# Cross-attention: each head's three product terms on 64 array rows, two heads of a pair side by side

## The chip, the cores and the metric

The kernel runs on all 8 cores of one Trainium2 chip, one batch element per core, with no exchange between cores. The time is that of the device, in microseconds, for the slowest core.

## What is computed

For each of 8 batch elements, `query` is 512x256 and `key_value` 512x256, with 16 heads of 16 dimensions:

```python
qkv_q = query @ Wq.T + bq          # and K, V from key_value
scores = jnp.einsum('bhqd,bhkd->bhqk', Q, K) / np.sqrt(16)
attn = jax.nn.softmax(scores, axis=-1)
context = jnp.einsum('bhqk,bhkd->bhqd', attn, V)
x = context.reshape(B, Sq, 256) @ W_o.T + b_o + query
return (x - mu) / jnp.sqrt(var + 1e-5) * ln_gamma + ln_beta
```

All of it is in float32.

## The kernel before

The code writes the instructions of each engine by hand, in order, with semaphores between them; nothing is scheduled by a planner. Matmuls that need more than one pass's precision split each operand into a rounded part ("high", type float32r) and the rest, and add three products: high by high, rest by high, high by rest.

Projections (L302 to L314): Q and K are projected in two blocks of 8 heads, with heads' dimensions on the partitions and 512 positions along them. ScalarE reads each result and writes its high part (`high_part`, L497), VectorE its rest (`rest_part`, L558), into `q_parts` and `k_parts`. V is projected in four row tiles (`project_v`, L316), the last of them between score calls 1 and 2.

Stacks: heads are taken in 4 groups of 4, that is 2 pairs of heads. So that one matmul adds all three products of the scores, the three terms are stacked on the partitions by DMA (`term`, L204): 32 rows per term (two heads of 16 dimensions), 96 rows in all. Each group has 6 transfers of 128 KB from SBUF to SBUF; SP issues four of them (`stack_group`, L237) and POOL two (L791). The rows of both heads of a pair stand in the same stack, so a head's scores need the other head's query rows to be zero: the queries land in `q_pairs`, and VectorE (`split_heads`, L564; for half of group 0, ScalarE, L519 to L522) multiplies them by a column of ones and zeros into `q_stack`, once per head of the pair. From group 2 on, SP and POOL wait with a group's transfers for `heads_split` of two groups before, since `q_pairs` has two buffers.

The attention loop (L438 to L448) has 16 steps, one for each group and tile of 128 keys. A step has two score calls (`score`, L334), each of two heads by 512 queries into one of three ring slots of two PSUM banks, and one `attend` (L361), which multiplies the probabilities of four heads by the values, on four strips of 32 array columns, one per head. ScalarE takes one exponential per score call over both banks of a slot (L530). In the last group the steps go by halves of the queries instead, with four heads by 256 queries per score call. `score(s)` waits for the exponential of three calls before, and `attend(n)` for the probabilities of its step. When the loop ends, VectorE divides and transposes, TensorE multiplies by W_o and adds the residual, ScalarE takes the squares, POOL the inverse root, VectorE the scale, and SP stores (L401 to L423, L504, L784, L707 to L726).

On POOL, the order is: a small fill, the load of `qk_bias`, a fill of `v_ones` (L805), the stack transfers of groups 0 to 3, the addition of the output bias to the residual (L810), the roots. On SP: the loads of weights and inputs, stacks 0 and 1, further loads, stack 2, loads, stack 3, loads.

Of the kernel before, what the change touches and what calls it, by code (L numbers as in the profile page):

```python
# [23 lines left out]
B, S, D, HEADS = 8, 512, 256, 16  # L24
# [14 lines left out]
TERMS = 3  # L39
PAIR_ROWS = 2 * DK  # L40
STACK = TERMS * PAIR_ROWS
K_TERMS = (0, 1, 0)
# [35 lines left out]
def cross_attention(nc, x_t, ctx_t, x_rows, w_qk, w_v, w_o, qk_bias_in, v_bias_in, o_bias_in, gamma_in, beta_in,  # L78
                    consts_in, out):
    with ExitStack() as stack:  # L80
# [6 lines left out]
        def sem(name):  # L87
# [4 lines left out]
        ident, head_sum = consts[:, 0:P], consts[:, P:P + PAIRS]  # L92
        qk_bias = sb("qk_bias", [P, 4 + 2])
        v_bias = sb("v_bias", [P, 2 * D])
# [15 lines left out]
        q_parts = sb("q_parts", [P, BLOCKS, 2, S], F32R)  # L110
        k_stack = sb("k_stack", [STACK, PAIRS, S], F32R)
        q_pairs = sb("q_pairs", [STACK, 2, SLOTS, S], F32R)
        q_stack = sb("q_stack", [STACK, 2, PAIRS, S], F32R)
        v_ones = sb("v_ones", [P, T, HEADS, 2 * DK])
# [45 lines left out]
        residual_loaded, consts_loaded = sem("residual_loaded"), sem("consts_loaded")  # L160
        warm_ready, ones_ready, power_ready = sem("warm_ready"), sem("ones_ready"), sem("power_ready")
        projected, v_projected = sem("projected"), sem("v_projected")
        part_high, part_rest = sem("part_high"), sem("part_rest")
        k_stacked, k_stacked_pool, q_stacked, q_stacked_pool, heads_split = [
            [sem(f"{n}_{g}") for g in range(GROUPS)]
            for n in ("k_stacked", "k_stacked_pool", "q_stacked", "q_stacked_pool", "heads_split")]
        v_ready = sem("v_ready")
# [36 lines left out]
        def term(g, t, of_q):  # L204

            rows, b, first = slice(t * PAIR_ROWS, (t + 1) * PAIR_ROWS), g // BLOCKS, g % BLOCKS * GROUP_ROWS
            if of_q:
                pairs, part = q_pairs[rows, g % 2], q_parts[first:first + GROUP_ROWS, b, Q_TERMS[t], :]
            else:
                pairs = k_stack[rows, g * SLOTS:(g + 1) * SLOTS, :]  # L210
                part = k_parts[first:first + GROUP_ROWS, b, K_TERMS[t], :]
            return pairs.bitcast(F32), part.bitcast(F32)

        def head_of_pairs(g, half):

            pairs = slice(g * SLOTS, (g + 1) * SLOTS)
            return q_stack[:, half, pairs], q_pairs[:, g % 2], qk_bias[0:STACK, 4 + half:5 + half]

# [14 lines left out]
        def _(sp):  # L233
# [3 lines left out]
            def stack_group(g):  # L237

                b = g // BLOCKS
                if g >= 2:  # L240
                    sp.wait_ge(heads_split[g - 2], 2)
                if g % BLOCKS == 0:
                    sp.wait_ge(part_high, (Q0, Q1)[b] + 1)
                for t in Q_BY_SP:
                    if g % BLOCKS == 0 and Q_TERMS[t]:
                        sp.wait_ge(part_rest, (Q0, Q1)[b] + 1)
                    sp.dma_start(*term(g, t, True)).then_inc(q_stacked[g], 16)
                if g % BLOCKS == 0:
                    sp.wait_ge(part_high, (K0, K1)[b] + 1)
                for t in K_BY_SP:  # L250
                    if g % BLOCKS == 0 and K_TERMS[t]:
                        sp.wait_ge(part_rest, (K0, K1)[b] + 1)
                    sp.dma_start(*term(g, t, False)).then_inc(k_stacked[g], 16)
# [39 lines left out]
        def _(pe):  # L293
# [40 lines left out]
            def score(s):  # L334

                if s % (2 * T) == 0:

                    g = s // (2 * T)
                    pe.wait_ge(k_stacked[g], 16 * len(K_BY_SP))
                    pe.wait_ge(k_stacked_pool[g], 16 * len(K_BY_POOL))  # L340
                    pe.wait_ge(heads_split[g], 2)
                if s == 2:
                    pe.wait_ge(part_rest, Q1 + 1)
                elif s >= RING:

                    pe.wait_ge(probs_ready, s - RING + 1)
                if s < 2 * LAST:
                    n, part = divmod(s, 2)
                    g, kt = divmod(n, T)
                    heads, q0, q1 = (GROUP * g + 2 * part, GROUP * g + 2 * part + 1), 0, S  # L350
                else:
                    half, kt = part_of_last(s)
                    heads, q0, q1 = range(HEADS - GROUP, HEADS), half * S // 2, (half + 1) * S // 2
                for i, head in enumerate(heads):
                    bank, col = divmod(i * (q1 - q0), S)
                    last = nc.tensor.matmul(scores[:, s % RING, bank, col:col + q1 - q0],  # L356
                                            k_stack[:, head // 2, kt * P:(kt + 1) * P],
                                            q_stack[:, head % 2, head // 2, q0:q1], start=True, stop=True)
                last.then_inc(scores_ready, 1)

            def attend(n):  # L361
# [15 lines left out]
                else:  # L377
                    for part in range(2):
# [6 lines left out]
                        for j in range(GROUP):  # L385
                            pair, col = divmod(j * S // 2, S)
                            last = nc.tensor.matmul(  # L387
                                context_bank(g, q0, q1)[LANES * j:LANES * (j + 1)], v_ones[:, kt, GROUP * g + j, :],
                                probs[:, n % PROBS, 2 * part + pair, col:col + S // 2], start=kt == 0, stop=kt == T - 1)
                last.then_inc(probs_used, 1)  # L390
# [65 lines left out]
            with pe.If(flag == 0):  # L456
                i = 0
                for g in range(GROUPS):
                    for j in range(GROUP):
                        pair, half = divmod(GROUP * g + j, 2)  # L460
                        for t in range(T):
# [3 lines left out]
                            if i >= 2:  # L465
                                pe.wait_ge(row_probs_ready, i - 1)
                            nc.tensor.matmul(score_bank, q_stack[:, half, pair, t * P:(t + 1) * P], k_stack[:, pair],
                                             start=True, stop=True).then_inc(row_scores, 1)
                            pe.wait_ge(row_probs_ready, i + 1)
# [21 lines left out]
        def _(act):  # L491
# [26 lines left out]

            out_q, in_q, mark = head_of_pairs(0, 0)  # L519
            act.wait_ge(q_stacked[0], 16 * len(Q_BY_SP))  # L520
            act.wait_ge(q_stacked_pool[0], 16 * len(Q_BY_POOL))
            nc.scalar.activation(out_q, in_q.bitcast(F32), ACT.Copy, scale=mark).then_inc(heads_split[0], 1)  # L522
            high_part(Q1)
# [23 lines left out]
        def _(dve):  # L547
# [10 lines left out]
            def rest_part(n):  # L558
# [3 lines left out]
                                               ALU.subtract).then_inc(part_rest, 1)  # L562

            def split_heads(g, halves):  # L564

                dve.wait_ge(q_stacked[g], 16 * len(Q_BY_SP))
                dve.wait_ge(q_stacked_pool[g], 16 * len(Q_BY_POOL))
                for half in halves:
                    out_q, in_q, mark = head_of_pairs(g, half)
                    nc.vector.tensor_scalar(out_q, in_q.bitcast(F32), mark, None, ALU.mult).then_inc(heads_split[g], 1)  # L570

# [168 lines left out]
            rest_part(K1)  # L740
            split_heads(0, (1,))
            rest_part(Q1)
            add_v_bias(0)
            add_v_bias(1)
            split_heads(1, (0, 1))
            find_peaks()
            compare_bound()
            split_heads(2, (0, 1))
            centre_weights()
            normalize_group(0, 0)  # L750
            split_heads(3, (0, 1))
            centre_residual()
# [30 lines left out]
        def _(pool):  # L783
# [7 lines left out]
            def stack_group(g):  # L791

                b = g // BLOCKS
                if g >= 2:
                    pool.wait_ge(heads_split[g - 2], 2)
                for terms, n, of_q, done in ((Q_BY_POOL, (Q0, Q1)[b], True, q_stacked_pool),
                                             (K_BY_POOL, (K0, K1)[b], False, k_stacked_pool)):
                    if g % BLOCKS == 0:
                        pool.wait_ge(part_high, n + 1)
                    for t in terms:  # L800
                        pool.dma_start(*term(g, t, of_q)).then_inc(done[g], 16)  # L801

            nc.gpsimd.memset(minus_half[:], -0.5).then_inc(power_ready, 1)
            pool.dma_start(qk_bias[:], qk_bias_in).then_inc(qk_bias_loaded, 16)
            nc.gpsimd.memset(v_ones[:, :, :, DK:2 * DK], 1.0).then_inc(ones_ready, 1)  # L805
            for g in range(GROUPS):
# [16 lines left out]
def build():  # L823
    nc = bass.Bass("TRN2", target_bir_lowering=False)

    def given(name, shape):
# [3 lines left out]
            given("w_qk", (P, 4, C, P)), given("w_v", (P, C, D)), given("w_o", (P, C, D)),  # L830
            given("qk_bias_in", (P, 4 + 2)), given("v_bias_in", (2 * D,)), given("o_bias_in", (D,)),
            given("gamma_in", (D,)), given("beta_in", (D,)), given("consts_in", (P, P + PAIRS))]
# [43 lines left out]
```

## Time and profile before

| | |
|---|---|
| median of 3 runs | 68.67 us (68.61 to 69.19) |
| span of the profiled execution, slowest of 8 cores | 67.0 us |
| span of its fastest core | 64.3 us |
| busy share of the span: TensorE, ScalarE, VectorE, POOL | 79%, 60%, 57%, 16% |
| time of 32 exponentials (L530) | 30.8 us busy |
| 80 score matmuls (L356) | 19.3 us busy |

All rows are from core 0, the slowest. Times are microseconds from the start of its span unless marked ns. PE is TensorE's matmuls, PEld its weight loads, DVE VectorE, ACT ScalarE, SP SyncE, and a name with q is that engine's sequencer. A matmul's duration includes its way through the array, so matmuls overlap and their starts tell more than their durations. A granted clock of 1.00 is 2.4 GHz, 0.5 is 1.2 GHz. The profile's time for one execution is its span; the timed runs also contain what lies around it.

### The profile page before, as it was taken

How to read it: one execution, taken by the hardware profiler on the slowest of the kernel's cores; microseconds unless marked ns; L12 is line 12 of the kernel's file. 1: busy time of each engine (PE TensorE's matmuls, PEld its weight loads, DVE VectorE, ACT ScalarE, POOL GpSimd, SP SyncE). 2: the span in 40 equal slices, each digit the busy share in tenths (PEclk: the TensorE clock that was granted, in tenths of full speed). 3: DMA queues.
4: the chain of work that ended last, by engine and by line, in shares of the span. 5: the costliest groups of instructions: out<-in, count | busy, mean ns of one | idle time of the engine just before them, and what ended most of it. 6: DMA issues, size and time to landing. Idle time of an engine off the chain costs nothing.

```text
span 67.0 us, 1174 instructions; the slowest of 8 cores (64.3 to 67.0 us)
## 1 busy us (share of the span) xinstructions
PE 52.7 (79%) x327; PEld 29.1 (43%) x327; DVE 38.4 (57%) x89; ACT 40.5 (60%) x52; POOL 11.0 (16%) x20
## 2 busy tenths in 40 slices
PE   0897105999976999999999999999999999970000
PEld 0314004876855724452444324444476558940000
DVE  2064005958934499219899998988261265587000
ACT  0000079529451999998888988889888960540000
POOL 2900000035415006000292000000000000363000
PEclk9999996589999999999999999999999999999995
DMA  0676998028999999899961000000000000015230
GB/s 0 204 43 161 267 345 216 17 59 196 229 205 235 201 278 221 82 308 203 205 175 46 0 0 0 0 10 0 0 0 0 0 0 0 0 20 153 91 88 10
DMA packets 4571, 7.15 MB, mean 107 GB/s; under 512 B 720, under 2 KB 2256, under 8 KB 4560
## 3 DMA queue, kind: packets, MB, share of 16 engines
q1 hardware_dynamic: 4144, 5.97, 36.9%
q0 software_dynamic: 416, 1.05, 7.3%
q8 instruction: 5, 0.08, 0.7%
q14 instruction: 6, 0.05, 0.3%
HBM read 3.35 MB, written 0.52 MB: 58 GB/s over the span
## 4 chain that ended last, share of the span: by engine, by line
PE 64%; DMA 16%; issue 3%; ACT 3%; DVE 2%; SPq 1%; POOL 1%; ACTq 1%; DVEq 0%; POOLq 0%
PE scores L356 27%; PE pv L374 18%; DMA xT<-x_t 10%; DMA k_stack<-k_parts 6%; PE pv L387 6%; PE scores L312 6%; PE scores L414 2%; PE scores L407 2%; SPq L235 1%; DVE k_parts L561 1%; PE pv L326 1%; ACT k_parts L502 1%; ACT xT_hi L495 1%; POOL rstd L788 1%; PE pv L407 1%
## 5 line engine op out<-in xcount | busy, mean ns | idle before, releaser
L530 ACT ACTIVATE probs<-scores 128x1024 f32<-128x1024 f32 x32 | 30.8, 1026 | 4.7 <-PE scores L356 4.6
L356 PE MATMUL scores<-q_stack,k_stack 96*128 96x512 f32 (+1 forms) x80 | 19.3, 369 | 1.2 <-DMA k_stack<-k_parts 1.1
L356 PEld LDWEIGHTS scores<-q_stack,k_stack 96*128 96x128 f32 x80 | 12.2, 188 | 12.9 <-issue 11.8
L374 PE MATMUL pv<-probs,v_ones 128*32 128x512 f32 x96 | 12.8, 604 | 0.0
L495 ACT ACT_TABLE_LOAD x1 | 1.3, 1283 | 8.7 <-DMA xT<-x_t 8.7
L788 POOL TENSOR_TENSOR rstd<-var,minus_half 128x1 f32<-128x1 f32 x4 | 2.2, 558 | 23.3 <-ACT squares L508 23.3
L612 DVE STREAM_TRANSPOSE turned<-pv 128x512 f32<-128x512 f32 (+1 forms) x5 | 3.0, 605 | 4.9 <-PE pv L387 3.4
L312 PE MATMUL scores<-xT_hi,qk_w_hi 128*128 128x512 f32 x4 | 2.4, 598 | 4.1 <-ACT xT_hi L495 3.8
L801 POOL DMA_DIRECT2D q_pairs<-q_parts x4 | 2.2, 542 | 17.3 <-ACT q_parts L502 13.0
L570 DVE TENSOR_SCALAR q_stack<-q_pairs,qk_bias 96x1024 fp32r<-96x1024 f32 x7 | 5.0, 744 | 0.0
L428 PE MATMUL pv<-warm 128*128 128x512 bf16 x7 | 3.1, 624 | 1.9 <-DVE warm L728 1.9
L556 DVE TENSOR_TENSOR xT_lo<-xT,xT_hi 128x512 fp32r<-128x512 f32 x2 | 1.4, 692 | 4.9 <-ACT xT_hi L495 4.8
L387 PE MATMUL pv<-probs,v_ones 128*32 128x256 f32 x64 | 4.1, 385 | 0.0
L810 POOL TENSOR_TENSOR residual<-residual,o_bias 128x1024 f32<-128x1024 f32 x1 | 2.5, 2537 | 6.7 <-DMA residual<-x_rows 6.7
L374 PEld LDWEIGHTS pv<-probs,v_ones 128*32 128x32 f32 x96 | 1.9, 108 | 3.9 <-issue 3.7
L312 PEld LDWEIGHTS scores<-xT_hi,qk_w_hi 128*128 128x128 f32 x4 | 0.9, 237 | 6.0 <-issue 5.9
L577 DVE TENSOR_TENSOR v_ones<-pv,v_bias 128x512 f32<-128x512 f32 x2 | 1.4, 686 | 2.0 <-PE pv L326 2.0
L670 DVE SCALAR_TENSOR_TENSOR o_w_lo<-o_w,o_w_mean,o_w_hi 128x256 fp32r<-128x256 f32 x1 | 2.4, 2427 | 0.1
L801 POOL DMA_DIRECT2D k_stack<-k_parts x4 | 2.1, 534 | 1.5 <-ACT k_parts L502 1.5
L326 PE MATMUL pv<-v_w_hi,cT_hi 128*128 128x256 f32 x8 | 2.3, 292 | 0.0
L387 PEld LDWEIGHTS pv<-probs,v_ones 128*32 128x32 f32 x64 | 1.7, 109 | 1.4 <-issue 0.3
L428 PEld LDWEIGHTS pv<-warm 128*128 128x128 bf16 x7 | 0.9, 135 | 3.2 <-issue 3.2
(91 smaller groups left out, 76.1 us busy)
## 6 DMA issues: line engine op xcount, KB each, us to landing
q_pairs<-q_parts SPq DMA_DIRECT2D x8, 128.0 KB, 4.6
k_stack<-k_parts SPq DMA_DIRECT2D x8, 128.0 KB, 4.5
qk_w<-w_qk SPq DMA_DIRECT2D x4, 128.0 KB, 6.9
xT<-x_t SPq DMA_DIRECT2D x2, 256.0 KB, 4.9
cT<-ctx_t SPq DMA_DIRECT2D x2, 256.0 KB, 7.5
q_pairs<-q_parts POOLq DMA_DIRECT2D x4, 128.0 KB, 3.6
k_stack<-k_parts POOLq DMA_DIRECT2D x4, 128.0 KB, 4.1
residual<-x_rows SPq DMA_DIRECT2D x1, 512.0 KB, 7.9
```

Source lines behind the costliest of these rows:

```text
L312: last = nc.tensor.matmul(qk_bank[n], weight_parts[w][:, n, c], data_parts[d][:, c], start=i == 0, stop=i == C * TERMS - 1)
L326: last = nc.tensor.matmul(bank, lhs, rhs, start=start, stop=stop)
L356: last = nc.tensor.matmul(scores[:, s % RING, bank, col:col + q1 - q0], k_stack[:, head // 2, kt * P:(kt + 1) * P], q_stack[:, head % 2, h ...
L374: last = nc.tensor.matmul(pv[LANES * j:LANES * (j + 1), g % 2, :], v_ones[:, kt, GROUP * g + j, :], probs[:, n % PROBS, j, :], start=kt == ...
L387: last = nc.tensor.matmul(context_bank(g, q0, q1)[LANES * j:LANES * (j + 1)], v_ones[:, kt, GROUP * g + j, :], probs[:, n % PROBS, 2 * par ...
L428: nc.tensor.matmul(pv[:, 0, :], warm[:, 0:P], warm[:], start=True, stop=True)
L530: nc.scalar.activation(probs[:, n % PROBS, 2 * part:2 * part + 2, :], scores[:, s % RING], ACT.Exp, scale=SCORE_SCALE).then_inc(probs_read ...
L570: nc.vector.tensor_scalar(out_q, in_q.bitcast(F32), mark, None, ALU.mult).then_inc(heads_split[g], 1)
L612: nc.vector.transpose(turned[:, b0:b1].rearrange("p n r -> p (n r)"), context_bank(g, b0 * LANES, b1 * LANES)).then_inc(pv_copied, 1)
L788: nc.gpsimd.tensor_tensor(rstd[:, t:t + 1], var[:, t:t + 1], minus_half[:], ALU.pow).then_inc(rstd_ready, 1)
L801: pool.dma_start(*term(g, t, of_q)).then_inc(done[g], 16)
L810: nc.gpsimd.tensor_tensor(residual[:], residual[:], o_bias[:].unsqueeze(1).to_broadcast([P, T, D]), ALU.add).then_inc(bias_added, 1)
```

## The change

Each head now has 64 partitions of its own in both stacks, with the three terms of a dimension on three neighbouring rows and a fourth row left zero. The two heads of a pair use rows 0 to 63 and 64 to 127, and a score matmul takes one half. Their outputs go to two banks: the bank is the head's place in its pair (in the last group too, and the read of the probabilities follows). The masked queries, `q_pairs`, `split_heads`, ScalarE's part of it, the marks and the `heads_split` waits are gone. The unused rows must be zero, so POOL clears both stacks whole, in eight pieces, ahead of the transfers, and SP and POOL wait for a group's two pieces before they issue its transfers. TensorE waits for the query transfers themselves.

```diff
+HALF = P // 2
+ROWS_OF_A_DIM = HALF // DK
...
-        k_stack = sb("k_stack", [STACK, PAIRS, S], F32R)
-        q_pairs = sb("q_pairs", [STACK, 2, SLOTS, S], F32R)
-        q_stack = sb("q_stack", [STACK, 2, PAIRS, S], F32R)
+        k_stack = sb("k_stack", [P, PAIRS, S], F32R)
+        q_stack = sb("q_stack", [P, PAIRS, S], F32R)
...
+            b, first = g // BLOCKS, g % BLOCKS * GROUP_ROWS
+            stacks, parts, which = (q_stack, q_parts, Q_TERMS[t]) if of_q else (k_stack, k_parts, K_TERMS[t])
+            tile = stacks[t::ROWS_OF_A_DIM, g * SLOTS:(g + 1) * SLOTS, :]
+            return tile.bitcast(F32), parts[first:first + GROUP_ROWS, b, which, :].bitcast(F32)
+
+        def rows_of(head):
+
+            return slice(head % 2 * HALF, (head % 2 + 1) * HALF)
...
-                if g >= 2:
-                    sp.wait_ge(heads_split[g - 2], 2)
+                sp.wait_ge(stacks_cleared, 2 * g + 2)
...
-                    pe.wait_ge(heads_split[g], 2)
+                    pe.wait_ge(q_stacked[g], 16 * len(Q_BY_SP))
+                    pe.wait_ge(q_stacked_pool[g], 16 * len(Q_BY_POOL))
...
-                    bank, col = divmod(i * (q1 - q0), S)
+                    bank, col = i % 2, i // 2 * (q1 - q0)
                     last = nc.tensor.matmul(scores[:, s % RING, bank, col:col + q1 - q0],
-                                            k_stack[:, head // 2, kt * P:(kt + 1) * P],
-                                            q_stack[:, head % 2, head // 2, q0:q1], start=True, stop=True)
+                                            k_stack[rows_of(head), head // 2, kt * P:(kt + 1) * P],
+                                            q_stack[rows_of(head), head // 2, q0:q1], start=True, stop=True)
...
-            out_q, in_q, mark = head_of_pairs(0, 0)
-            act.wait_ge(q_stacked[0], 16 * len(Q_BY_SP))
-            act.wait_ge(q_stacked_pool[0], 16 * len(Q_BY_POOL))
-            nc.scalar.activation(out_q, in_q.bitcast(F32), ACT.Copy, scale=mark).then_inc(heads_split[0], 1)
...
-            split_heads(0, (1,))
...
-            split_heads(1, (0, 1))
...
-            split_heads(2, (0, 1))
...
-            split_heads(3, (0, 1))
...
-                if g >= 2:
-                    pool.wait_ge(heads_split[g - 2], 2)
+                pool.wait_ge(stacks_cleared, 2 * g + 2)
...
-            nc.gpsimd.memset(v_ones[:, :, :, DK:2 * DK], 1.0).then_inc(ones_ready, 1)
+
+            for g in range(GROUPS):
+                pairs = slice(g * SLOTS, (g + 1) * SLOTS)
+                nc.gpsimd.memset(q_stack[:, pairs].bitcast(F32), 0.0).then_inc(stacks_cleared, 1)
+                nc.gpsimd.memset(k_stack[:, pairs].bitcast(F32), 0.0).then_inc(stacks_cleared, 1)
+                if g == 0:
+                    nc.gpsimd.memset(v_ones[:, :, :, DK:2 * DK], 1.0).then_inc(ones_ready, 1)
```

## Rows read from the trace of the kernel before

**Rows 1.** The page's head and its busy times, as shares of the span.

```profile
span 67.0 us, 1174 instructions; the slowest of 8 cores (64.3 to 67.0 us)
PE 52.7 (79%) x327; PEld 29.1 (43%) x327; DVE 38.4 (57%) x89; ACT 40.5 (60%) x52; POOL 11.0 (16%) x20
```

**Rows 2.** The chain that ended last, in order: start, us, what.

```profile
16.22 4.19 DMA k_stack<-k_parts
...
20.77 1.17 PE scores L356 x4
...
38.15 1.12 PE scores L356 x4
39.27 0.99 PE pv L374 x8
...
53.72 1.90 PE pv L387 x32
```

**Rows 3.** Waits: engine and line <- releaser: us in total, times, longest.

```profile
ACT probs L530 <- PE scores L356: 4.6, 13, 2.2
...
PE scores L356 <- DMA k_stack<-k_parts: 1.1, 1, 1.1
```

**Rows 4.** Timeline of ScalarE: start, us, operation, count [idle before].

```profile
21.56 6.52 ACT L530 ACTIVATE probs<-scores 128x1024 f32<-128x1024 f32 x7 [2.21 <-PE scores L356]
...
53.82 1.02 ACT L530 ACTIVATE probs<-scores 128x1024 f32<-128x1024 f32 x1 [0.20 <-PE scores L356]
```

**Rows 5.** Stretches: busy us; then granted clock, DMA share, GB/s (third: ScalarE alone).

```profile
17.00:21.00 4.00, 2.85 (x21) 2.48 (x20) 2.75 (x5) 1.72 (x2) 1.51 (x3) 1.00 0.98 221
...
57.00:61.00 4.00, 2.90 (x20) 2.40 (x18) 3.14 (x8) 1.85 (x8) 2.06 (x4) 1.00 0.10 26
...
22.50:27.90 5.40, 5.40 (x7) 1.00 1.05 204
```

**Rows 6.** Timeline of TensorE in one step, and a score block of the last group.

```profile
37.08 0.64 PE L374 MATMUL pv<-probs,v_ones 128*32 128x512 f32 x4
37.08 0.14 PEld L374 LDWEIGHTS pv<-probs,v_ones 128*32 128x32 f32 x5 [0.37 <-issue]
38.08 0.50 PE L356 MATMUL scores<-q_stack,k_stack 96*128 96x512 f32 x1
38.41 0.63 PE L356 MATMUL scores<-q_stack,k_stack 96*128 96x512 f32 x2
38.87 0.40 PE L356 MATMUL scores<-q_stack,k_stack 96*128 96x512 f32 x1
39.20 0.62 PE L374 MATMUL pv<-probs,v_ones 128*32 128x512 f32 x2
...
48.70 1.21 PE L356 MATMUL scores<-q_stack,k_stack 96*128 96x256 f32 x8
```

**Rows 7.** Timeline of POOL, VectorE, ScalarE around fills and splits; L570 is a group.

```profile
2.35 0.97 POOL L805 MEMSET v_ones<- 128x1024 f32 x1
4.70 0.43 DVE L551 CAST xT_hi<-xT 128x512 fp32r<-128x512 f32 x1 [0.22 <-DMA xT<-x_t]
10.78 0.76 PE L312 MATMUL scores<-xT_hi,qk_w_hi 128*128 128x512 f32 x1 [3.77 <-ACT xT_hi L495]
13.81 0.56 POOL L801 DMA_DIRECT2D q_pairs<-q_parts  x1 [10.49 <-ACT q_parts L502]
17.62 1.16 ACT L522 ACTIVATE q_stack<-q_pairs,qk_bias 96x1024 fp32r<-96x1024 f32 x1 [0.93 <-DMA q_pairs<-q_parts]
33.08 2.54 POOL L810 TENSOR_TENSOR residual<-residual,o_bias 128x1024 f32<-128x1024 f32 x1 [6.69 <-DMA residual<-x_rows]
33.48 2.43 DVE L670 SCALAR_TENSOR_TENSOR o_w_lo<-o_w,o_w_mean,o_w_hi 128x256 fp32r<-128x256 f32 x1
...
L570 DVE TENSOR_SCALAR q_stack<-q_pairs,qk_bias 96x1024 fp32r<-96x1024 f32 x7 | 5.0, 744 | 0.0
```

**Rows 8.** Transfers into `k_stack`: us from issue to landing, all twelve.

```profile
DMA to landing us min/median/max: 2.7/4.3/8.9
```

More of the change, by code:

```diff
@@ L39 @@
 TERMS = 3
-PAIR_ROWS = 2 * DK
-STACK = TERMS * PAIR_ROWS
+HALF = P // 2
+ROWS_OF_A_DIM = HALF // DK
 K_TERMS = (0, 1, 0)
@@ L92, in cross_attention @@
         ident, head_sum = consts[:, 0:P], consts[:, P:P + PAIRS]
-        qk_bias = sb("qk_bias", [P, 4 + 2])
+        qk_bias = sb("qk_bias", [P, 4])
         v_bias = sb("v_bias", [P, 2 * D])
@@ L161, in cross_attention @@
         warm_ready, ones_ready, power_ready = sem("warm_ready"), sem("ones_ready"), sem("power_ready")
+        stacks_cleared = sem("stacks_cleared")
         projected, v_projected = sem("projected"), sem("v_projected")
         part_high, part_rest = sem("part_high"), sem("part_rest")
-        k_stacked, k_stacked_pool, q_stacked, q_stacked_pool, heads_split = [
+        k_stacked, k_stacked_pool, q_stacked, q_stacked_pool = [
             [sem(f"{n}_{g}") for g in range(GROUPS)]
-            for n in ("k_stacked", "k_stacked_pool", "q_stacked", "q_stacked_pool", "heads_split")]
+            for n in ("k_stacked", "k_stacked_pool", "q_stacked", "q_stacked_pool")]
         v_ready = sem("v_ready")
@@ L204, in term @@
         def term(g, t, of_q):
[L206 to L217, printed above, removed]
+            b, first = g // BLOCKS, g % BLOCKS * GROUP_ROWS
[4 more added lines that the diff above has]
+            return slice(head % 2 * HALF, (head % 2 + 1) * HALF)
         def context_bank(g, q0, q1):
@@ L385, in attend @@
                         for j in range(GROUP):
-                            pair, col = divmod(j * S // 2, S)
+                            bank, col = j % 2, j // 2 * S // 2
                             last = nc.tensor.matmul(
                                 context_bank(g, q0, q1)[LANES * j:LANES * (j + 1)], v_ones[:, kt, GROUP * g + j, :],
-                                probs[:, n % PROBS, 2 * part + pair, col:col + S // 2], start=kt == 0, stop=kt == T - 1)
+                                probs[:, n % PROBS, 2 * part + bank, col:col + S // 2], start=kt == 0, stop=kt == T - 1)
                 last.then_inc(probs_used, 1)
@@ L459, in _ @@
                     for j in range(GROUP):
-                        pair, half = divmod(GROUP * g + j, 2)
+                        head = GROUP * g + j
                         for t in range(T):
@@ L466, in _ @@
                                 pe.wait_ge(row_probs_ready, i - 1)
-                            nc.tensor.matmul(score_bank, q_stack[:, half, pair, t * P:(t + 1) * P], k_stack[:, pair],
-                                             start=True, stop=True).then_inc(row_scores, 1)
+                            nc.tensor.matmul(score_bank, q_stack[rows_of(head), head // 2, t * P:(t + 1) * P],
+                                             k_stack[rows_of(head), head // 2], start=True,
+                                             stop=True).then_inc(row_scores, 1)
                             pe.wait_ge(row_probs_ready, i + 1)
@@ L562, in rest_part @@
                                                ALU.subtract).then_inc(part_rest, 1)
[L564 to L570, printed above, removed]
             def add_v_bias(half):
@@ L830, in build @@
             given("w_qk", (P, 4, C, P)), given("w_v", (P, C, D)), given("w_o", (P, C, D)),
-            given("qk_bias_in", (P, 4 + 2)), given("v_bias_in", (2 * D,)), given("o_bias_in", (D,)),
+            given("qk_bias_in", (P, 4)), given("v_bias_in", (2 * D,)), given("o_bias_in", (D,)),
             given("gamma_in", (D,)), given("beta_in", (D,)), given("consts_in", (P, P + PAIRS))]
@@ L855 @@
     w_qk = np.stack([rows_in(part.T) for part in (q_w[0], k_w[0], k_w[1], q_w[1])], axis=1)
-    marks = np.zeros((P, 2), np.float32)
-    marks[np.arange(P), np.arange(P) // DK % 2] = 1
-    qk_bias = np.concatenate([q_b[0], k_b[0], k_b[1], q_b[1], marks], axis=1)
+    qk_bias = np.concatenate([q_b[0], k_b[0], k_b[1], q_b[1]], axis=1)
     w_o = np.asarray(L0_xattn_W_o).T.reshape(C, 2, GROUP, DK, D).transpose(2, 1, 3, 0, 4).reshape(P, C, D)
```

## The prediction

> **What bounds the kernel now.** I read the page's first lines, then the chain that ended last, the waits, and the timeline of one step of the attention loop. The profiled execution spans 67.0 us on its slowest core, and TensorE is busy in 79% of it against 60% for ScalarE [rows 1]. The reader should see in the chain that nothing but TensorE stands on it from the first scores to the end of the attention: 1.12 us of scores, 0.99 us of context, over and over, 2.11 us per step of two score calls and one attend [rows 2]. ScalarE, which turns scores into probabilities, waits 13 times on those score matmuls [rows 3]. But early in the loop, before TensorE has lost its head start of three score slots, ScalarE runs seven exponentials in 6.52 us [rows 4] and is busy for all 5.40 us of a stretch inside [rows 5]. One alone takes 1.02 us [rows 4], so back to back the pace is (6.52 - 1.02) / 6 = 0.917 us, or 1.83 us per step. TensorE is the bound at 2.11 and ScalarE stands right behind it at 1.83: that second number, not zero, is the floor for any saving on TensorE.
>
> **The score matmuls.** Now the four 512-column matmuls of a step start at 38.08, 38.41, 38.64 (two take 0.63 where one takes 0.40) and 38.87, and the context follows at 39.20 [rows 6]: gaps of 0.33, 0.23, 0.23, 0.33. The change puts the two heads of a pair on rows 0 to 63 and 64 to 127, with outputs in two banks. No row of before shows two row halves at work together. The bounds are: they still queue (saving 0), or the second starts with the first (one 0.23 saved per pair, 0.46 per step). The nearest row is L374, whose four matmuls on four column strips take 0.64 us together where two take 0.62, and whose weight loads start five in 0.14 us [rows 6]. Parts of the array that share nothing do run together here, so I take the 0.46. A step then costs TensorE 2.11 - 0.46 = 1.65 us, under ScalarE's 1.83. Only 0.28 of the 0.46 is needed to hand the bound to ScalarE; the rest becomes idle time of TensorE. The gaps of 0.33 on going over between score and context stay. Two more such gaps come where the last value projection sits between score calls 1 and 2; at 0.33 less 0.23 each they hide behind the exponentials of slots 0 and 1.
>
> Sum of the loop: the first exponential started 0.79 us after the first matmul (20.77 [rows 2], 21.56 [rows 4]): 0.33 until the second matmul, 0.40 for it, 0.06 to hand over. If both start together and take the 0.50 of a first one [rows 6], that is 0.56, so 0.2 earlier, at 21.36. The last exponential then ends at 21.36 + 31 x 0.917 + 1.02 = 50.8, against 53.82 + 1.02 = 54.84 now [rows 4]: 4.0 us. Behind it come the rest of the context, 0.78 us (53.72 + 1.90 - 54.84 [rows 2]), the output, the norm and the store; none of it changes, and VectorE, which feeds it, loses work. So the whole 4.0 us should reach the end.
>
> **The masked query stack goes.** That is seven VectorE multiplications, 5.0 us, and one on ScalarE from 17.62 to 18.78 [rows 7]. I cost this at nothing. VectorE is not on the chain in the loop, and ScalarE's piece ended 1.6 us before the last key term landed at 16.22 + 4.19 = 20.41 [rows 2], for which the first scores waited 1.1 us [rows 3]. It does let ScalarE read the last query projection 1.16 us earlier, so that POOL issues its terms of group 2 earlier; they join engines that are already 0.98 busy [rows 5] and could make the key term some 0.2 us later. SP and POOL no longer wait for the split of groups 0 and 1 before groups 2 and 3. Only the first score call waited for a transfer [rows 3], so this gains nothing either.
>
> **The transfers.** As many, of the same size, on the same queues; each destination is now 32 rows four apart instead of 32 neighbours. Landing takes 2.7 to 8.9 us [rows 8]. Bounds for the key term that releases the first scores: 4.19 as now, plus the 0.2 above, or 2.7, which lands it at 18.9; then TensorE, free at 20.77 - 1.1 = 19.7, sets the first score, 1.1 us earlier. I take no change, since the source rows and the bytes are the same.
>
> **Clears on POOL.** There are eight of 128x1024 in front of all of POOL's stack transfers. The nearest row, the fill of v_ones with as many elements, takes 0.97 us [rows 7]. Two stand ahead of that fill, six behind: the last ends at 2.35 + 9 x 0.97 = 11.1 us, before POOL's first stack transfer at 13.81 [rows 7]; SP's first transfer waits for two clears, done at 4.3. Cost 0, hidden by POOL's idle time. Can they hold up VectorE? POOL's addition at 33.08 held L670 for 2.43 us, until 35.9, just past the addition's own end at 35.6 [rows 7]. If each clear did the same, VectorE's two early casts (the later at 4.70) would come up to 0.97 late each, which the 3.77 us cover that TensorE idles after its first three products; and the last clear could hold VectorE's next work, which follows the same xT_hi as the matmul at 10.78, until 11.1 [rows 7]. So the bounds are 0 and 0.3, and I take 0. The Trainium skill (SBUF — State Buffer, Who interferes with whom) says that GpSimd and VectorE can exclude each other for a whole instruction, but that a VectorE instruction with two SBUF inputs is held up only by a GpSimd instruction that reads SBUF. The held L670 agrees, as the addition reads; by that rule a clear can touch only the casts and the sum stays 4.0, by the wider reading it is 3.7.
>
> **Sum.** 4.0 us off. The profiled execution spans 67.0; the median of the runs is 68.67, 1.7 us more that lie around the span and that the change does not touch: 68.67 - 4.0 = 64.6 us (4.04 before rounding).
>
> **Rivals.** (1) The transfers land sooner: the spread destinations relieve the DMA engines, 0.98 busy at 221 GB/s [rows 5], and the wait of 1.1 us goes: 64.6 - 1.1 = 63.5. Against it, the source rows are as narrow as before. The Trainium skill (SBUF — State Buffer, Door 1: The DMA port swizzle) says that rows 0 to 31 reach no more than 8 of 16 ports and all 128 rows reach 16, which would speed up the writing side alone. (2) The halves run together but their weights load one behind the other, no closer than the 0.13 at which the eight 256-column matmuls of the last group start (1.21 us, each about 0.28 [rows 6]). The 512-column steps are then 1.78 us and still hidden, but the last group gains nothing: four steps at 2.11, 4 x 0.28 = 1.1 us lost: 65.7. (3) The change does not do what it says: the halves queue, a step stays 2.11 us, and the time 68.5. For it: no row shows row halves together. (4) Slower: clears nearer to POOL's addition of the same size, 2.54 us [rows 7], than to the fill. Up to (13.81 - 3.32) / 8 = 1.3 us each they are free; beyond that each 0.1 us delays POOL's transfers by 0.8, and from 1.3 + 4.0 / 8 = 1.8 us the whole gain is gone. At 2.54 the last ends at 3.32 + 8 x 2.54 = 23.6, 9.8 us late, and the time is about 74. Against it: the nearest row is a fill. (5) TensorE's granted clock falls from 2.4 to 1.2 GHz because it idles more. A step could double to 3.3 us, 1.2 over now; four of the steps at that level would eat the gain. Against it: in the stretches 17 to 21 and 57 to 61 TensorE is busy for only 2.85 and 2.90 of 4 us at a granted clock of 1.00 [rows 5], and after the change it is busier (1.65 of 1.83).
>
> **How the numbers follow.** Forecast (ScalarE sets the pace, 64.6) 0.50; rival 1 (63.5) 0.20; rival 2 (65.7) 0.14; rival 3 (68.5) 0.10; rivals 4 and 5 together 0.06. The forecast's own bounds: a pace of 0.90 to 0.93 (0.4 either way over 31), clears up to +0.3, contention up to +0.2, so 64.2 to 65.5. The range runs from rival 1 with the fast pace, 63.0, to rival 2 with the small losses, 66.4, and leaves out rivals 3 to 5. Less than about 1% (0.7 us) could not be told from no change: faster 0.84 (forecast, 1 and 2), same 0.10 (3), slower 0.06 (4 and 5).
>
> **What would show it.** Right: score matmuls of a pair starting within 0.02 us of each other; exponentials about 0.917 us apart without idle time; a chain that ScalarE leads in the loop; TensorE idle about 0.2 us per step; the last exponential ending near 50.8. Wrong: pair gaps of 0.23 (rival 3) or 0.13 (rival 2, felt in the last group); a first exponential before 21 (rival 1) or well after 21.6 (rival 4); a granted clock under 1.00 inside the loop (rival 5); or exponentials longer than 1.02 us because TensorE now writes two banks at once, which no row excludes.

## The result and the profile after

The changed kernel takes 66.53 us (66.44 to 67.12, four runs), the kernel before, timed with it, 68.77 us (68.61 to 69.19, four runs). The ratio is 0.974 [0.968, 0.979] (in brackets its 95% interval), a gain of 2.2 us. Forecast were 64.6 us and a range of 63.0 to 66.4, so the result lies just above the range. The direction was right, and just over half of the 4.0 us came out. In some executions the cores of one die run slower; medians and ranges below contain these, ratios leave them out.

The head and busy times of the page after, as [rows 1]:

```profile
span 64.7 us, 1172 instructions; the slowest of 8 cores (63.5 to 64.7 us)
PE 48.2 (74%) x327; PEld 24.9 (39%) x327; DVE 40.5 (63%) x82; ACT 38.1 (59%) x51; POOL 17.9 (28%) x28
```

This execution took 66.45 us, so 1.75 us lie around the span, as before. VectorE is the odd one: it lost seven multiplications, 5.0 us [rows 7], and is busy for 2.1 us more than before. The chain that ended last says why (after, core 0; start, us, what; as [rows 2]):

```profile
1.07 2.40 DMA qk_w<-w_qk
3.56 7.03 DVE qk_w_hi L545
...
11.03 0.43 DVE xT_hi L545
...
11.70 5.47 PE scores L307 x12
17.26 0.70 ACT k_parts L500
18.05 0.76 DVE k_parts L555
18.88 3.68 DMA k_stack<-k_parts
22.55 0.46 issue
23.01 0.51 PE scores L353 x2
...
36.36 0.85 PE scores L353 x4
...
51.65 1.40 ACT probs L524
```

One cast of 128x256 on VectorE takes 7.03 us, on the path, ahead of the first projection. The timeline of VectorE and POOL after (core 0) has its other side, as [rows 7]:

```profile
3.56 7.02 DVE L545 CAST qk_w_hi<-qk_w 128x256 fp32r<-128x256 f32 x1 [1.83 <-DMA qk_w<-w_qk]
11.03 0.42 DVE L545 CAST xT_hi<-xT 128x512 fp32r<-128x512 f32 x1
14.30 0.28 DVE L545 CAST qk_w_hi<-qk_w 128x256 fp32r<-128x256 f32 x1
...
2.32 0.97 POOL L789 MEMSET q_stack<- 128x1024 f32 x1
3.21 0.97 POOL L790 MEMSET k_stack<- 128x1024 f32 x1
...
9.46 0.97 POOL L790 MEMSET k_stack<- 128x1024 f32 x1
```

The same cast takes 0.28 us at 14.30. At 3.56 it begins under the second of nine fills and ends at 10.58, when the ninth has ended at 10.43. A fill records 0.97 us, but the next starts 0.89 us after it: the row has no gap. The cast after it follows at 11.03, and TensorE's first product at 11.70. [rows 7] has the second cast at 4.70, and the product behind it came at 5.38 on that core. On all eight cores the first cast takes 6.1 to 7.0 us and the products start at 11.70 to 11.72, so the fills now set the start of every core where its own loads did, and the spans lie closer together (63.5 to 64.7, before 64.3 to 67.0).

What follows from there: before, TensorE had three of the twelve products of Q and K behind it when its long wait ended at 10.78 [rows 7]; now all twelve come from 11.70 on, 0.43 us apart. TensorE's stretches on a core after where the granted clock is recorded in steps (after, core 2; us, then busy us of PE, PEld, DVE, ACT, POOL, granted clock, DMA share, GB/s) show its price:

```profile
11.70:13.00 1.30, 1.29 (x3) 1.07 (x4) 1.30 (x3) 0.00 (x0) 0.00 (x0) 0.50 0.10 38
13.00:15.00 2.00, 2.00 (x6) 1.52 (x6) 1.59 (x4) 0.30 (x1) 0.00 (x0) 0.50 0.00 0
15.00:16.50 1.50, 1.50 (x7) 1.16 (x6) 1.00 (x2) 0.39 (x1) 0.52 (x1) 0.75 0.00 0
16.50:17.50 1.00, 1.00 (x6) 0.83 (x5) 0.10 (x2) 0.81 (x2) 0.03 (x1) 1.00 0.68 143
```

The first nine products run at 0.50, that is 1.2 GHz, after TensorE had done nothing since its warming matmuls ended at about 5. (Core 0's record reads 1.00 here, but its products stand as far apart as core 2's, 0.43 us, where those at 2.4 GHz stand 0.23 apart.) The lower clock after a wait is not new. Before, core 0's products from 10.78 to 13.8 ran at it too:

```profile
10.70:13.80 3.10, 3.02 (x7) 2.37 (x8) 2.94 (x6) 1.98 (x4) 0.00 (x0) 0.50 0.34 72
```

What is new is a start 0.92 us later with three more products behind it, on core 0 all twelve at the lower pace. So K's key term is issued at 18.88 on core 0 where [rows 2] has 16.22: 2.66 us late.

ScalarE's waits after, as [rows 3], and its timeline, as [rows 4]:

```profile
ACT probs L524 <- PE scores L353: 2.8, 1, 2.8
```

```profile
23.61 29.44 ACT L524 ACTIVATE probs<-scores 128x1024 f32<-128x1024 f32 x32 [2.82 <-PE scores L353]
```

All 32 exponentials now form one block without idle time. From the first one's start to the last one's end it is 29.44 us, on every core; before it was 33.28 (54.84 - 21.56 [rows 4]). The first starts at 23.61 and not at 21.56. For core 0: +2.05 to the first exponential, -3.84 in the loop, and the rest of the span 0.57 shorter, in all -2.36, from a span of 67.05 to one of 64.69. As the medians over the eight cores: first exponential 21.13 to 23.30, loop 33.29 to 29.44, rest 11.27 to 11.51.

TensorE in one step after (core 0), to be laid beside [rows 6]; the last row is the same place cut at its first 0.02 us:

```profile
35.74 0.61 PE L371 MATMUL pv<-probs,v_ones 128*32 128x512 f32 x4
36.29 0.91 PE L353 MATMUL scores<-q_stack,k_stack 64*128 64x512 f32 x4
37.12 1.06 PE L371 MATMUL pv<-probs,v_ones 128*32 128x512 f32 x8
38.12 0.91 PE L353 MATMUL scores<-q_stack,k_stack 64*128 64x512 f32 x4
...
36.29 0.49 PE L353 MATMUL scores<-q_stack,k_stack 64*128 64x512 f32 x2
```

Four score matmuls take 0.91 us, and two of them start inside 0.02 us: the heads of a pair run at once. A step is 38.12 - 36.29 = 1.83 us, ScalarE's pace, in place of 2.11.

### The profile page after: what moved, and what is told of

It is laid out like the page before. It is cut to its first block, busy times and chain, and to the rows that moved or that the text cites. A ratio compares the mean times of both kernels' runs of the same rounds, so it can differ in the third digit from the quotient of the medians.

```text
span 64.7 us, 1172 instructions; the slowest of 8 cores (63.5 to 64.7 us)
## 1 busy us (share of the span) xinstructions
PE 48.2 (74%) x327; PEld 24.9 (39%) x327; DVE 40.5 (63%) x82; ACT 38.1 (59%) x51; POOL 17.9 (28%) x28
## 3 DMA queue, kind: packets, MB, share of 16 engines
HBM read 3.35 MB, written 0.52 MB: 60 GB/s over the span
## 4 chain that ended last, share of the span: by engine, by line
PE 35%; issue 16%; ACT 15%; DVE 14%; DMA 9%; ACTq 1%; POOL 1%; DVEq 0%; POOLq 0%; SPq 0%
ACT probs L524 14%; DVE qk_w_hi L545 11%; PE scores L353 9%; PE pv L371 9%; PE scores L307 8%; DMA k_stack<-k_parts 6%; DMA qk_w<-w_qk 4%; PE scores L411 2%; PE scores L404 2%; DVE k_parts L555 1%; ACT k_parts L500 1%; PE pv L384 1%; POOL rstd L770 1%; PE pv L404 1%; DVE result L706 1%
## 5 line engine op out<-in xcount | busy, mean ns | idle before, releaser
L524 ACT ACTIVATE probs<-scores 128x1024 f32<-128x1024 f32 x32 | 29.4, 1200 | 2.8 <-PE scores L353 2.8
L353 PE MATMUL scores<-q_stack,k_stack 64*128 64x512 f32 (+1 forms) x80 | 14.2, 418 | 1.1 <-DMA k_stack<-k_parts 0.7
L353 PEld LDWEIGHTS scores<-q_stack,k_stack 64*128 64x128 f32 x80 | 7.2, 184 | 13.9 <-issue 13.4
L545 DVE CAST qk_w_hi<-qk_w 128x256 fp32r<-128x256 f32 x2 | 7.3, 3653 | 1.8 <-DMA qk_w<-w_qk 1.8
L609 DVE TENSOR_TENSOR context<-turned,recip 128x256 f32<-128x256 f32 (+1 forms) x5 | 4.0, 799 | 0.5
L782 POOL DMA_DIRECT2D q_stack<-q_parts x4 | 2.1, 534 | 6.8 <-ACT q_parts L500 6.8
L789 POOL MEMSET q_stack<- 128x1024 f32 x4 | 3.9, 970 | 0.0
L790 POOL MEMSET k_stack<- 128x1024 f32 x4 | 3.9, 970 | 0.0
L500 ACT ACTIVATE q_parts<-scores,qk_bias 128x512 fp32r<-128x512 f32 x2 | 1.4, 689 | 4.2 <-PE scores L307 4.2
L371 PEld LDWEIGHTS pv<-probs,v_ones 128*32 128x32 f32 x96 | 1.9, 108 | 2.7 <-issue 2.5
```

What stands on the lines that cost most here:

```text
L371: last = nc.tensor.matmul(pv[LANES * j:LANES * (j + 1), g % 2, :], v_ones[:, kt, GROUP * g + j, :], probs[:, n % PROBS, j, :], start=kt == ...
L500: nc.scalar.activation(hi, qk_bank[n], ACT.Identity, bias=bias).then_inc(part_high, 1)
L524: nc.scalar.activation(probs[:, n % PROBS, 2 * part:2 * part + 2, :], scores[:, s % RING], ACT.Exp, scale=SCORE_SCALE).then_inc(probs_read ...
L545: nc.vector.tensor_copy(hi, whole).then_inc(high_ready[n], 1)
L609: nc.vector.tensor_tensor(context[:, b0:b1, r:r + DK], turned[:, b0:b1, 0:DK], recip[:, b0:b1].unsqueeze(2).to_broadcast([P, b1 - b0, DK]) ...
L789: nc.gpsimd.memset(q_stack[:, pairs].bitcast(F32), 0.0).then_inc(stacks_cleared, 1)
```

## The experiments

The expectations call the theories by letters. A: the fills keep VectorE's casts out, and through them delay everything up to the first exponential; its form A1 says that only the unbroken row does it, so that a gap between two fills would free the cast. C: the loop's gain is that matmuls on the two row halves run at the same time. E: the spread destination rows make the stack transfers land sooner. The other letters are rivals to these, and say what they expect where they are quoted. Medians of the first exponential and of the loop are over the eight cores of the profiled execution.

**e1: the fills alone, added to the kernel before.**

```diff
-            nc.gpsimd.memset(v_ones[:, :, :, DK:2 * DK], 1.0).then_inc(ones_ready, 1)
+            for n in range(2 * PROBS):
+                nc.gpsimd.memset(probs[:, n // 2, 2 * (n % 2):2 * (n % 2) + 2, :], 0.0).then_inc(probs_filled, 1)
+                if n == 1:
+                    nc.gpsimd.memset(v_ones[:, :, :, DK:2 * DK], 1.0).then_inc(ones_ready, 1)
...
+            act.wait_ge(probs_filled, 2 * PROBS)
```

> The kernel before, with eight fills of 128x1024 on POOL in front and behind the fill of v_ones as in the changed kernel, here over the still unused probabilities (ScalarE waits for them before its first exponential, which comes long after). Theory A: fills that follow one another without a gap keep VectorE's first cast waiting until the last has ended. Then the cast of qk_w takes about 7 us and ends near 10.6 instead of 3.95, the first products of the projection start near 11.7 instead of 5.4, the first exponential is 1.5 to 2.2 us later, and the time is 70.3 to 71.0 us. Rival B: the late first exponential of the changed kernel comes from its transfers or its waits for the fills, not from the cast. Then the cast may be late too, but TensorE's idle time covers it: 68.8 us, within 0.5.

72.41 us (71.69 to 72.98) against 68.63 (67.52 to 69.28): ratio 1.063 [1.041, 1.086]. The cast, and TensorE's wait for it (e1, core 4):

```profile
3.60 7.02 DVE L552 CAST qk_w_hi<-qk_w 128x256 fp32r<-128x256 f32 x1 [1.87 <-DMA qk_w<-w_qk]
...
11.74 0.77 PE L312 MATMUL scores<-xT_hi,qk_w_hi 128*128 128x512 f32 x1 [6.85 <-DVE xT_hi L552]
```

The fills alone bring the long cast. ScalarE's wait for the fills is only there so that `probs` is free; they end at 10.5, long before the first exponential. The first exponential comes at 24.48 instead of 21.13, 3.35 us late. The size is above what was expected, partly because on three cores (1, 4 and 5) the loop also grew from 33.3 to 34.5 us. Two stretches of core 4 (same columns as above):

```profile
22.00:25.00 3.00, 0.84 (x4) 0.74 (x5) 1.19 (x2) 0.05 (x1) 1.05 (x2) 1.00 1.03 176
25.00:28.00 3.00, 3.00 (x12) 2.62 (x11) 1.21 (x2) 2.26 (x3) 0.00 (x0) 0.52 1.08 178
```

TensorE, waiting for its late key term, is busy for 0.84 of 3 us, and then gets 1.2 GHz for the first steps of the loop. On the five cores whose loop kept its length the granted clock reads 1.00 in the second stretch.

**e2: the changed kernel, its fills held back until the two early casts are done.**

```diff
+            pool.wait_ge(high_ready[X0], 1)
             for g in range(GROUPS):
                 pairs = slice(g * SLOTS, (g + 1) * SLOTS)
```

> The changed kernel, with POOL's fills held until VectorE's two early casts are done (POOL waits for the high part of the first half of x). Theory A: the cast takes 0.3 us again, the first exponential starts between 21.0 and 21.7, the loop stays at 29.4 us, and the time is 64.1 to 64.9 us, so the 4.0 us of the loop reach the end. The fills then run to about 13.2 and may hold the third cast for some 0.3 us. Rival B: the first exponential stays near 23.5 and the time at 66.5 us.

66.22 us (65.66 to 66.75), ratio to before 0.973 [0.955, 0.991]: hardly less than the changed kernel (0.974), and the expected time was missed. The median first exponential comes at 22.65 instead of 23.30. VectorE, POOL and TensorE of core 3, the slowest:

```profile
5.08 0.29 DVE L545 CAST qk_w_hi<-qk_w 128x256 fp32r<-128x256 f32 x1 [3.35 <-DMA qk_w<-w_qk]
...
11.12 1.29 DVE L550 TENSOR_TENSOR cT_lo<-cT,cT_hi 128x512 fp32r<-128x512 f32 x2
12.33 3.94 DVE L545 CAST qk_w_hi<-qk_w 128x256 fp32r<-128x256 f32 x1
...
8.03 0.95 POOL L790 MEMSET q_stack<- 128x1024 f32 x1 [5.71 <-DVE xT_hi L545]
...
15.17 0.94 POOL L791 MEMSET k_stack<- 128x1024 f32 x1
...
16.41 0.77 PE L307 MATMUL scores<-cT_hi,qk_w_hi 128*128 128x512 f32 x1 [2.01 <-DVE qk_w_hi L545]
```

The early cast is back at 0.29 us. But a third cast now falls into the row of fills, waits until it ends at 16.11, and TensorE idles for 2.01 us. The stall was moved. It is so on six cores, where this cast takes 3.5 to 4.0 us and the first exponential comes at 22.4 to 23.4. On cores 2 and 6 the cast is ready only when the row is ending; it takes 0.29 and 0.37 us, and the first exponential comes at 21.46 and 21.60, as expected for all. The row also shows what is not held up: the subtractions of `cT_lo`, two inputs each, take 0.65 us apiece in the middle of the fills, as they do without them.

**e3 and e8: the changed kernel, POOL waiting for each fill's end before the next.** Both are the same kernel; e8 repeats it, timed with e5 to e7.

```diff
                 nc.gpsimd.memset(q_stack[:, pairs].bitcast(F32), 0.0).then_inc(stacks_cleared, 1)
+                pool.wait_ge(stacks_cleared, 2 * g + 1)
                 nc.gpsimd.memset(k_stack[:, pairs].bitcast(F32), 0.0).then_inc(stacks_cleared, 1)
+                pool.wait_ge(stacks_cleared, 2 * g + 2)
                 if g == 0:
                     nc.gpsimd.memset(v_ones[:, :, :, DK:2 * DK], 1.0).then_inc(ones_ready, 1)
+                    pool.wait_ge(ones_ready, 1)
```

> The changed kernel, with POOL waiting for the end of each fill before it starts the next, nine fills in all at the same place. Theory A1: the cast is kept out only because one fill starts before the one ahead has ended; with a gap between them it gets in after one fill, takes up to 1.3 us, and the time is 64.2 to 65.0 us. Rival A2: VectorE gets in only when POOL has nothing more to run; then the cast still takes over 7 us and the time is 66.5 to 67.2 us.

> The kernel with a wait behind each fill once more, unchanged, for an interval. If VectorE's casts were what the fills cost: 63 to 64.6 us, at least 4 us under the kernel before and 2 us under the changed kernel.

e3 takes 63.89 us (63.14 to 64.49), 0.3 less than was expected; too few of its runs are comparable for a ratio. e8 takes 63.72 us (62.71 to 64.17) against 68.69, ratio 0.921 [0.905, 0.936]. It is the fastest version here. VectorE, POOL and ScalarE of e8, core 0:

```profile
3.91 0.62 DVE L545 CAST qk_w_hi<-qk_w 128x256 fp32r<-128x256 f32 x1 [2.17 <-DMA qk_w<-w_qk]
6.50 0.43 DVE L545 CAST xT_hi<-xT 128x512 fp32r<-128x512 f32 x1 [1.44 <-DMA xT<-x_t]
...
2.33 0.97 POOL L789 MEMSET q_stack<- 128x1024 f32 x1
3.43 0.95 POOL L791 MEMSET k_stack<- 128x1024 f32 x1
4.50 0.95 POOL L794 MEMSET v_ones<- 128x1024 f32 x1
...
20.75 29.44 ACT L524 ACTIVATE probs<-scores 128x1024 f32<-128x1024 f32 x32 [2.56 <-PE scores L353]
```

The fills are as many and as long (0.95 to 0.97 us; one that starts under the cast at 6.50 takes 1.18), and the last ends later (12.09 us). Between two of them there is now a gap of 0.12 us, and the cast gets in at the first gap it meets: it ends at 4.53, right after the fill that ended at 4.38. The loop is unchanged at 29.44. The median first exponential is at 20.60 in e3 and at 19.97 in e8, in place of 23.30: the unbroken row costs 2.7 to 3.3 us there, and e1 had given 3.35 from the other side. As e3 and e8 are one kernel, their 0.6 us are also what this median moves from one execution to the next. A1 holds.

**e6: the spaced fills alone, on the kernel before.** e1 with `pool.wait_ge(probs_filled, n + 1)` behind each fill, and one more behind that of `v_ones`.

> The kernel before with the eight added fills over the unused probabilities, as in the run with fills alone, but with POOL waiting for the end of each before the next. Theory A (only the unbroken row of fills costs): the cast takes up to 1.1 us, TensorE's idle time covers it, and the time is that of the kernel before, 68.3 to 69.1 us. Rival G (fills cost by their number, or by what they write): 70 us or more, as with the unbroken row (72.4).

69.01 us (67.93 to 70.77), ratio 0.999 [0.991, 1.006]. The casts take up to 1.1 us on the eight cores, up to about 0.8 us late, and that costs nothing that the time shows. So it is not POOL's work or the writing of 4 MB that costs; the rival that expected a cost here falls.

**e7: two heads on the same half.** The base is e3; in the first twelve steps a score call takes two heads of the same row half, alternating so that all four matmuls between two attends use one half. The read of the probabilities follows.

```diff
-                    heads, q0, q1 = (GROUP * g + 2 * part, GROUP * g + 2 * part + 1), 0, S
+                    which = (n + part) % 2
+                    heads, q0, q1 = (GROUP * g + which, GROUP * g + 2 + which), 0, S
...
-                            probs[:, n % PROBS, j, :], start=kt == 0, stop=kt == T - 1)
+                            probs[:, n % PROBS, 2 * ((n + j) % 2) + j // 2, :], start=kt == 0, stop=kt == T - 1)
```

> As the kernel with a wait behind each fill, but in the first twelve steps all four score matmuls that stand between two attends take heads on the same 64 rows (in even steps heads 0, 2 and then 1, 3; in odd steps the other way round), so that no two halves can work at once within a block. The last group is left as it is. Theory C (two halves at work at once): gaps of 0.33, 0.23, 0.23, 0.33 again, 2.1 us per step in twelve steps, a loop of 31.6 to 32.5 us instead of 29.44, and 66.0 to 67.1 us. Rival D (64-row matmuls and loads are cheaper by themselves): loop 29.4 to 29.8 us and the time of the kernel with pairs, near 63.9.

66.55 us (66.26 to 67.0), ratio to before 0.969 [0.960, 0.978], against e8's 63.72, timed with it: +2.8 us between the medians, 3.3 by the two ratios. TensorE of core 1, the slowest:

```profile
36.57 1.19 PE L354 MATMUL scores<-q_stack,k_stack 64*128 64x512 f32 x4
37.69 1.07 PE L372 MATMUL pv<-probs,v_ones 128*32 128x512 f32 x8
38.69 0.50 PE L354 MATMUL scores<-q_stack,k_stack 64*128 64x512 f32 x1
```

A step is 38.69 - 36.57 = 2.12 us, that of before (2.11), although each matmul still uses only 64 rows; four of them take 1.19 us in place of 0.91. The loop grows by 2.6 us, from 29.44 to 32.02; the last group, left as it is, keeps its saving. So the saving in a step comes from running the halves together and not from the shorter matmuls or the rest of the new layout. C is shown.

**e4, a first and inconclusive try of this**, on e2, took heads `GROUP * g + part` and `GROUP * g + 2 + part`, so that between two attends stood two matmuls on one half and then two on the other.

> As the kernel with the fills behind the casts, but in the first twelve steps a score call takes two heads that stand on the same 64 rows (heads 0 and 2, then 1 and 3 of a group) and no pair; the matmuls are the same in number, shape and banks, and the read of the probabilities follows. The last group is left as it is. Theory C: the gain in the loop comes from two halves of the array at work at once; then the two matmuls of a call start about 0.23 us apart again, a step costs TensorE 1.98 to 2.11 us, and the loop is 2 to 3.4 us longer than with pairs: 66.3 to 68.1 us. Rival D: 64-row matmuls and loads are cheaper by themselves; then the time is that of the other kernel, 64.1 to 64.9 us.

67.17 us (66.08 to 67.7), ratio to before 0.990 [0.966, 1.014], loop 29.70. On core 5 the four matmuls take 1.16 us in one step (at 37.06) and 0.84 to 0.92 in the others between 27.9 and 43: the first matmul on one half starts 0.13 us after the last on the other, where two on one half stand 0.23 apart. The halves went on overlapping, so the run spoke for neither side; e7 was built for that reason.

**e5: the spread destinations alone, on the kernel before.** The three terms of a dimension stand on neighbouring rows, three apart, as in the change; the marks follow.

```diff
-            rows, b, first = slice(t * PAIR_ROWS, (t + 1) * PAIR_ROWS), g // BLOCKS, g % BLOCKS * GROUP_ROWS
+            rows, b, first = slice(t, STACK, TERMS), g // BLOCKS, g % BLOCKS * GROUP_ROWS
```

> The kernel before, with each term's 32 destination rows three apart over the 96 rows of the stack instead of next to each other (the column of ones and zeros follows); nothing else. Theory E: the spread destination is why transfers into the stacks land about 1 us sooner in the changed kernel (median 3.5 against 4.3 us). Then the median falls to 3.2 to 3.8 us here, the first exponential comes 0.5 to 1.1 us earlier, and the time is 67.6 to 68.2 us. Rival F: they land sooner because fewer transfers are under way at that time or because everything comes later; then the median stays above 4.1 us and the time is 68.4 to 69.0 us.

Landing of the transfers into `k_stack` on core 2, before, after and in e5, as [rows 8]:

```profile
DMA to landing us min/median/max: 2.7/6.0/9.5
```

```profile
DMA to landing us min/median/max: 2.5/3.8/5.0
```

```profile
DMA to landing us min/median/max: 2.3/3.7/7.2
```

The median falls on all eight cores, from 4.1 to 6.0 us before to 3.7 to 3.9 in e5; core 0, whose row the prediction used, shows little of it, 4.3 to 3.9. So the destination's spread alone makes them land sooner. The key term that releases the first scores takes 4.2 us before and 3.6 in e5 (medians over the cores). In time it is little: 68.21 us (67.5 to 68.84) against 68.69 (67.63 to 69.74), with too few comparable runs for a ratio, so the 0.5 us are not separated from the spread of the runs. The median first exponential is 0.6 us earlier, no more than e3 and e8 lie apart.

## Why the prediction was right or wrong

**The bound and the pace: right.** ScalarE sets the pace. The exponentials are (51.65 - 23.61) / 31 = 0.905 us apart, 0.917 forecast, without idle time. From first start to last end the forecast was 31 x 0.917 + 1.02 = 29.45 us, and it is 29.44. That these agree so closely is luck: the pace was 0.4 us quicker over the 31 steps, and the last record 0.4 us longer (1.40 and not 1.02). Of the signs, the chain that ScalarE leads holds in part: from 26 to 37 the chain that ended last still goes through TensorE, and only from there through ScalarE.

**The halves run together: right.** The pair starts within 0.02 us, and e7 takes it back for 2.8 us. Rivals 2 and 3 fall, rival 2 also because the last group is inside the same unbroken block of exponentials. Rival 5 did not come, by a stretch inside the loop (after, core 0; columns as above):

```profile
25.00:50.00 25.00, 24.62 (x192) 8.79 (x191) 17.97 (x44) 25.00 (x29) 2.37 (x1) 1.00 0.42 106
```

The granted clock reads 1.00 there on all eight cores, core 2 among them.

One sign was read wrongly ahead: exponentials longer than 1.02 us were to speak against the forecast. The page's group of them after reads otherwise:

```profile
L524 ACT ACTIVATE probs<-scores 128x1024 f32<-128x1024 f32 x32 | 29.4, 1200 | 2.8 <-PE scores L353 2.8
```

The mean is 1200 ns, yet 32 of them fit into 29.4 us: their records overlap. The pace tells, not the length of one record.

**Clears on POOL: wrong, and this is the step that failed.** The prediction said that the casts "would come up to 0.97 late each, which the 3.77 us cover". It took from the held L670 that an instruction waits for one POOL instruction's end. In a row of nine with no gap, the end of one frees nothing, since the next is there: the cast waited for the whole row, 6.7 us beyond its own 0.29 (6.1 to 7.0 on the eight cores), and that is more than the cover. The upper bound of 0.3 us for this step should have reached to the row's end: 10.43 us, less the 3.56 at which the cast was ready, less the cover of 3.77, that is 3.1 us; the runs show 2.7 to 3.3 on the first exponential. The cover itself was real: e6 delays the casts by up to 0.8 us and pays nothing. The Trainium skill (SBUF — State Buffer, Who interferes with whom) says that the pair which GpSimd and VectorE share is held for a whole instruction, and that a two-input instruction of VectorE is not held up by a GpSimd instruction that only writes. The traces agree with the second (the subtractions in e2, 0.65 us each); for the first, the cast here waited for eight instructions (what was left of the second fill and the seven behind it), and with a gap of 0.12 us for about one.

**Rival 4** had the right place, the clears, and its sign came, a first exponential well after 21.6 (23.61). Its mechanism was wrong: each fill stayed at 0.97 us, and POOL's first stack transfer was late because of the casts, not of POOL's own row.

**The transfers: mis-sized.** "No change" was taken because "the source rows and the bytes are the same". The medians fell by 0.8 us on core 0 and by 1.9 to 2.2 on cores 2, 4 and 6, and by e5 the destination is what does it. This is rival 1's mechanism at half its size: the key term that releases the first scores took 3.6 us after and in e5 in place of 4.2 (medians over the cores), 0.6 us where rival 1 had 1.1.

**The masked query stack** at nothing: not tried by itself. With the fills spaced, the first exponential starts 0.5 to 1.2 us before that of the kernel before (21.13; 20.60 in e3, 19.97 in e8). 0.2 of it is the pair's common start as forecast, some 0.6 the transfers; what remains, -0.3 to 0.4 us, is no more than two executions of one kernel lie apart. So a cost of nothing is neither shown nor refuted.

**The sum.** Forecast was the last exponential's end at 50.8 us on core 0; it came at 53.05, and with the fills spaced at 20.75 + 29.44 = 50.19. By e8, the row of fills costs 3.3 us, and without it the first exponential is 1.0 us earlier than forecast (1.2 less 0.2): the sum is then 64.6 + 3.3 - 1.0 = 66.9, where 66.5 was measured. By e3 it is 64.6 + 2.7 - 0.3 = 67.0. With the gaps in the row, the 63.7 us lie between the forecast and rival 1.

## What to carry to other kernels

Instructions on POOL that cost nothing one at a time can cost as one block: where several fills follow each other without a wait, treat their whole row as one instruction, and look for VectorE's casts under it. Moving the row found the next cast on six of eight cores; a wait for the end of each fill cost POOL 0.2 us apiece (the ninth ends at 12.09 and not at 10.43), and took the kernel's median from 66.53 to 63.72 us. And cost the slack of an engine at the point where its output is needed first, not by its busy share: POOL was idle for ten microseconds, and its idle time was still not free.

## What the runs showed of the hardware beyond what was expected

- A cast on VectorE is kept out by back-to-back fills on POOL (0.97 us each, started 0.89 us apart) for as long as they last, 3.9 us in e2 and up to 7.0 us after. A gap of 0.12 us lets it in. Subtractions with two inputs ran at their usual length beside them (0.65 us each in e2).
- fp32r matmuls on rows 0 to 63 and 64 to 127, writing to two banks, start within 0.02 us of each other; on one half, four of them take 1.19 us in place of 0.91.
- SBUF-to-SBUF transfers of 128 KB from the same source rows land in a median of 3.7 to 3.9 us (eight cores) instead of 4.1 to 6.0 when their 32 destination rows lie three apart and not side by side.
- A late start can cost twice: in e1, after a stretch with TensorE busy for 0.84 of 3 us (core 4), its granted clock was 0.52 in the next three; on the three cores where it fell so, the loop was 1.2 us longer than on the others.
